# Channel attention on one core: statistics, maxima, first token loads and the weighted sum rearranged

### What does this kernel compute?

```python
def _L0_xattn_ref(q, k, v):                      # b=16, d=c=128, m=n=512
    h = 8
    qh = q.reshape(b * h, d // h, m)
    kh = k.reshape(b * h, d // h, -1)
    vh = v.reshape(b * h, c // h, -1)
    qk = jnp.einsum('bdm,bdn->bmn', qh, kh) / sqrt(d // h)
    sm = jax.nn.softmax(qk, axis=-1)
    return jnp.einsum('bmn,bcn->bcm', sm, vh).reshape(b, c, m)

x = x + jnp.tanh(g_xattn[0]) * _L0_xattn_ref(_layernorm(x), ctx, ctx)
x = x + jnp.tanh(g_ffn[0]) * _L0_ffn_ref(_layernorm(x), w1, w2, w3)
...
```

### Which lines change?

Six edits. The statistics of the next sequence are taken after four of a group's eight maxima and not after one. The maxima stay in fp32 and are turned by a matmul against 1/64 of the identity, so VectorE's scaling to fp16 goes; that matmul stands one unit later, with scores 13 units ahead. The weighted sum takes 512 columns at a time in every second unit, not 256 in each. The sums of the first four sequences are loaded and inverted in the middle of the stage, as 128x128 and not 32x512; their rows and inverses are loaded five and four groups before the end. The constants of three of the four key stacks are filled by GpSimd, as pairs of fp16 in fp32. The loads are split into functions that the token block calls too.

```diff
-            pool.tensor_copy(T["ident_half"][:, :], T["ident32"][:, :])...
+            pool.tensor_scalar(T["ident_64th"][:, :], T["ident32"][:, :], 1.0 / 64.0, None, ALU.mult)...
+    SUMS_AT = 12
-    ROWS_AT = 3
-    AHEAD = 14
+    ROWS_AT = 4
+    AHEAD = 13
...
+        def minus_64(eng, i, done):
+            pair = struct.unpack("<f", struct.pack("<ee", -64.0, -64.0))[0]
+            flat = ks[i][:, :, :].rearrange("p h m -> p (h m)").bitcast(F32)
+            for a in range(2):
+                ins = eng.memset(flat[64 * a + 32:64 * a + 64, :], pair)
+            ins.then_inc(done, 1)
...
-                if g == G - 3:
+                if g > 0:
+                    store_mix(g - 1)
+                if g == SUMS_AT:
                     tokens.load_sums(sp, 0, sums)
-                if g == G - 2:
+                if g == SUMS_AT + 5:
+                    tokens.store_inverse(sp, 0, sums)
+                if g == G - 5:
                     sp.wait_ge(heads.pieces_ready, B)
                     for par in range(2):
                         sp.wait_ge(pieces_out[par], 64 * (B // 2))
-                    tokens.load(sp, 0, sums)
-                if g > 0:
-                    store_mix(g - 1)
+                    tokens.load_rows(sp, 0)
+                if g == G - 4:
+                    tokens.load_inverse(sp, 0)
...
         def _(pool):
+            for i in range(1, 4):
+                minus_64(pool, i, more_keys_ready)
+            pool.wait_ge(more_keys_ready, 3)
...
+                    if s == 0 and g >= 2:
+                        dve.wait_ge(st_ready, use_rows(g - 2) + 1)
                     dve.tensor_reduce(both, sps[s % 2][:, :, :], AX, ALU.max).then_inc(s_used, 1)
-                if s1 == STEP:
-                    dve.wait_ge(s_used, g * STEP + STEP)
-                    dve.tensor_scalar(m2[g % 2][:, :], mx[g % 2][:, :], 1.0 / 64.0, None, ALU.mult).then_inc(m2_ready, 1)
-
-            for i in range(4):
-                for a in range(2):
-                    ins = dve.memset(ks[i][64 * a + 32:64 * a + 64, :, :], -64.0)
-                ins.then_inc(keys_ready, 1)
+            minus_64(dve, 0, keys_ready)
             for g in range(G):
-                reduces(g, 0, 1)
+                reduces(g, 0, 4)
                 b = g // 2 + 2
                 if g % 2 == 1 and 3 <= b < B:
                     heads.ln_stats(dve, b, b % 2, b // 2)
-                reduces(g, 1, STEP)
-            tokens.invert(dve, 0, sums)
+                if g == SUMS_AT + 3:
+                    tokens.invert(dve, 0, sums)
+                reduces(g, 4, STEP)
...
-                pe.transpose(stp[u % BANKS][:, :].bitcast(FP16)[0:16, 0:P], m2[g % 2][:, :], T["ident_half"][:, :])...
+                pe.matmul(stp[u % BANKS][0:16, 0:P], mx[g % 2][:, :], T["ident_64th"][:, :], start=True, stop=True)...
...
                 for j in range(4):
-                    ins = pe.matmul(mix_ps[32 * j:32 * j + 2 * R, cols], vt[b % 2][:, t, :, 4 * (g % 2) + j],
-                                    ex[2 * t + j % 2][:, j // 2, cols], start=(r == 0), stop=(t == 3), skip_group_check=True)
+                    ins = pe.matmul(mix_ps[32 * j:32 * j + 2 * R, :], vt[b % 2][:, t, :, 4 * (g % 2) + j],
+                                    ex[2 * t + j % 2][:, j // 2, :], start=(t == 0), stop=(t == 3))
...
-                    if g * STEP + s >= LAG:
-                        mix(g * STEP + s - LAG)
-            for k in range(G * STEP - LAG, G * STEP):
-                mix(k)
+                    k, half = divmod(g * STEP + s - LAG, 2)
+                    if k >= 0 and half == 0:
+                        mix(k)
+            mix(G * 4 - 1)
```

More of the change, by code:

```diff
@@ L11 @@
 import math
+import struct
 from contextlib import ExitStack
@@ L268, in _ @@
             pool.tensor_copy(T["ident16"][:, :], T["ident32"][:, :]).then_inc(T["ident_ready"], 1)
-            pool.tensor_copy(T["ident_half"][:, :], T["ident32"][:, :]).then_inc(T["ident_ready"], 1)
+            pool.tensor_scalar(T["ident_64th"][:, :], T["ident32"][:, :], 1.0 / 64.0, None, ALU.mult).then_inc(T["ident_ready"], 1)
             pool.memset(diag[:, :, :], 0.0).then_inc(diag_ready, 1)
@@ L579, in channel_attention_block @@
         ex = [sb(f"exp{s}", [P, 2, D], F32) for s in range(STEP)]
-        sums = sb("sums", [32, D], F32)
+        sums = sb("sums", [P, P], F32)
         mixed = [sb(f"mixed{i}", [P, D], F32) for i in range(2)]
         mx = [sb(f"maxima{i}", [P, 16], F32) for i in range(2)]
-        m2 = [sb(f"maxima_half{i}", [P, 16], FP16) for i in range(2)]
         mt = [sb(f"maxima_rows{i}", [16, P], FP16) for i in range(2)]
@@ L593, in channel_attention_block @@
         ones_ready = sem("stack_constants_ready")
-        keys_ready = sem("stack_constants_ready_by_vector")
+        keys_ready = sem("first_keys_cleared")
+        more_keys_ready = sem("keys_cleared")
         pieces_out, stack_in = heads.pieces_out, heads.stack_in
@@ L597, in channel_attention_block @@
         s_used = sem("scores_used")
-        m2_ready = sem("maxima_half_ready")
         mt_in = [sem(f"maxima_in{i}") for i in range(4)]
@@ L613, in use_rows @@
         def use_rows(g):
-            return 17 * (g - 1) + 9 if g > 0 else 0
-        assert ROWS_AT == 3
+            return 17 * (g - 1) + 3 + 2 * ROWS_AT if g > 0 else 0
+        def minus_64(eng, i, done):
[4 more added lines that the diff above has]
+            ins.then_inc(done, 1)
         @block.sync
@@ L631, in load_stack @@
                 sp.wait_ge(pieces_out[b % 2], (b // 2) * 64 + 64)
-                if g < 4:
-                    sp.wait_ge(keys_ready, g + 1)
+                if g == 0:
+                    sp.wait_ge(keys_ready, 1)
+                elif g < 4:
+                    sp.wait_ge(more_keys_ready, g)
                 else:
@@ L774, in rows_of_maxima @@
                 u = use_rows(g)
-                pe.wait_ge(m2_ready, g + 1)
+                pe.wait_ge(s_used, g * STEP + STEP)
                 wait(pe, st_used, u + 1 - BANKS)
-                pe.transpose(stp[u % BANKS][:, :].bitcast(FP16)[0:16, 0:P], m2[g % 2][:, :], T["ident_half"][:, :]).then_inc(st_ready, 1)
+                pe.matmul(stp[u % BANKS][0:16, 0:P], mx[g % 2][:, :], T["ident_64th"][:, :], start=True, stop=True).then_inc(st_ready, 1)
             def scores_t(g, s):
@@ L790, in mix @@
             def mix(k):
-                g, r = divmod(k, STEP)
-                t, cols = r // 2, slice(256 * (r % 2), 256 * (r % 2) + 256)
+                g, t = divmod(k, 4)
                 b = g // 2
-                if r == 0:
+                if t == 0:
                     pe.wait_ge(mix_used, g + 1)
@@ L798, in mix @@
                         pe.wait_ge(vt_in[b % 2], (b // 2) * 16 + 16)
-                if r % 2 == 0:
-                    pe.wait_ge(st_used, use_t(g, 2 * t + 1, 1) + 1)
+                pe.wait_ge(st_used, use_t(g, 2 * t + 1, 1) + 1)
                 for j in range(4):
-                    ins = pe.matmul(mix_ps[32 * j:32 * j + 2 * R, cols], vt[b % 2][:, t, :, 4 * (g % 2) + j],
-                                    ex[2 * t + j % 2][:, j // 2, cols], start=(r == 0), stop=(t == 3), skip_group_check=True)
-                if r % 2 == 1:
-                    ins.then_inc(mix_ready, 1)
+                    ins = pe.matmul(mix_ps[32 * j:32 * j + 2 * R, :], vt[b % 2][:, t, :, 4 * (g % 2) + j],
+                                    ex[2 * t + j % 2][:, j // 2, :], start=(t == 0), stop=(t == 3))
+                ins.then_inc(mix_ready, 1)
             pe.wait_ge(ones_ready, 2)
@@ L841, in max_rows @@
                     act.wait_ge(mt_in[(g - 2) % 4], ((g - 2) // 4) * 32 + 32)
-                act.activation(mt[g % 2][:, :], stp[u % BANKS][:, :].bitcast(FP16)[0:16, 0:P], ACT.Copy).then_inc(st_used, 1)
+                act.activation(mt[g % 2][:, :], stp[u % BANKS][0:16, 0:P], ACT.Copy).then_inc(st_used, 1)
             def copy_mix(g):
@@ L891, in load_sums @@
         rows = self.dram["mix"][bass.ds(it * self.TT, self.TT)].rearrange("b q (j r) m -> (b q j) r m", j=4)
-        sp.dma_start(sums[:, :], rows[:, 16, :]).then_inc(self.sums_in, 16)
+        sp.dma_start(sums[:, :], rows[:, 16, :].rearrange("h (c m) -> h c m", c=4)).then_inc(self.sums_in, 16)
     def invert(self, dve, it, sums):
@@ L896, in invert, with rows_of, store_inverse, load_rows @@
         dve.reciprocal(sums[:, :], sums[:, :]).then_inc(self.inverted, 1)
-    def load(self, sp, it, sums):
-        TT = self.TT
-        tok = lambda n: self.dram[n][bass.ds(it * TT, TT)]
+    def rows_of(self, n, it):
+        return self.dram[n][bass.ds(it * self.TT, self.TT)]
+    def store_inverse(self, sp, it, sums):
         sp.wait_ge(self.inverted, it + 1)
-        sp.dma_start(tok("inv").rearrange("b h m -> (b h) m"), sums[:, :]).then_inc(self.inv_out, 16)
+        sp.dma_start(self.rows_of("inv", it).rearrange("b h (c m) -> (b h c) m", c=4), sums[:, :]).then_inc(self.inv_out, 16)
+    def load_rows(self, sp, it):
```

(12 more changed lines are left out.)

### What did one profiled run look like?

One profiled execution on the slowest core, in us unless ns is written; L12 is line 12 of the kernel. 1 busy time (PEld: TensorE's weight loads), 2 busy tenths in 40 slices (PEclk: granted clock), 3 DMA queues, 4 the chain that ended last, 5 costly groups with the idle time before them and its releaser, 6 DMA issues.

```text
span 1425.3 us, 21179 instructions
## 1 busy us (share of the span) xinstructions
PE 1167.1 (82%) x7318; PEld 486.3 (34%) x7318; DVE 965.4 (68%) x1417; ACT 658.0 (46%) x1511; POOL 448.3 (31%) x574
## 2 busy tenths in 40 slices
PE   5677759898889889398869898779897789896698
PEld 2344432222222222143334343334343334343343
DVE  7998879898889878323876614967416858217855
ACT  2233337787779769321652222742223632325621
POOL 3835402454554540322440022520023420124300
PEclk9899877999999989789979999979999989999899
DMA  4101023545555473610330000500000600000000
GB/s 152 37 8 30 1 86 100 161 118 154 141 149 140 137 155 86 124 36 1 83 69 1 3 32 0 121 30 0 34 0 8 113 30 1 32 0 16 1 1 30
DMA packets 89050, 86.20 MB, mean 60 GB/s; under 512 B 15958, under 2 KB 67430, under 8 KB 88934
## 3 DMA queue, kind: packets, MB, share of 16 engines
q1 hardware_dynamic: 78310, 78.45, 19.6%
q0 software_dynamic: 10624, 6.29, 3.3%
HBM read 65.17 MB, written 25.70 MB: 64 GB/s over the span
## 4 chain that ended last, share of the span: by engine, by line
PE 38%; DVE 10%; issue 5%; ACT 3%; POOL 1%; DVEq 0%; ACTq 0%; POOLq 0%
PE y_ps L1370 9%; PE a_ps L1394 6%; PE b_ps L1401 5%; PE a_ps L1515 4%; PE b_ps L1520 3%; ACT probs L1570 2%; DVE max L1234 2%; DVE masked L1226 2%; PE w_ps L1466 2%; PE a_ps L1462 1%; PE b_ps L1462 1%; DVE neg_max L1235 1%; PE b_ps L1437 1%; PE w_ps L1362 1%; PE a_ps L1419 1%
## 5 line engine op out<-in xcount | busy, mean ns | idle before, releaser
L834 ACT ACTIVATE exp<-score_t_ps 128x512 f32<-128x512 f32 x512 | 278.4, 598 | 76.7 <-PE score_t_ps L787 65.5
L731 DVE TENSOR_REDUCE maxima<-score_ps 128x2 f32<-128x1024 f32 x256 | 299.4, 1219 | 19.5 <-PE score_ps L769 19.1
L802 PE MATMUL mix_ps<-exp,v_t 128*32 128x256 f32 x2048 | 181.4, 429 | 1.0 <-ACT mixed L848 0.8
L1549 ACT ACTIVATE silu<-a_ps 128x512 f32<-128x512 f32 x116 | 69.3, 597 | 244.3 <-PE a_ps L1515 153.7
L386 PE MATMUL nf_acc<-w_step,w_diag 128*128 128x512 bf16 (+1 forms) x720 | 126.1, 340 | 54.4 <-DVE w_step L322 54.4
L1205 DVE TENSOR_TENSOR hidden<-b_ps,silu 128x512 f32<-128x512 f32 x44 | 30.4, 692 | 185.5 <-PE b_ps L1401 185.5
L769 PE MATMUL score_ps<-k_stack,q_stack 48*128 48x512 f16 x512 | 108.1, 418 | 37.5 <-DVE maxima L731 30.4
L322 DVE TENSOR_SCALAR w_step<-w_natural 128x704 bf16<-128x704 bf16 x312 | 120.9, 463 | 12.4 <-PE nf_acc L386 11.5
L1101 POOL TENSOR_TENSOR hidden_lo<-hidden,hidden_hi 128x512 f16<-128x512 f32 x44 | 50.9, 1156 | 232.9 <-ACT hidden_hi L1557 232.9
L1570 ACT ACTIVATE probs<-masked,neg_max 128x128 f32<-128x128 f32 x256 | 99.4, 390 | 50.4 <-DVE neg_max L1235 50.3
L787 PE MATMUL score_t_ps<-q_stack,k_stack 49*128 49x512 f16 x512 | 105.9, 409 | 10.1 <-ACT exp L834 6.3
(11 more groups left out here) (200 smaller groups left out, 2092.9 us busy)
## 6 DMA issues: line engine op xcount, KB each, us to landing
pieces_dram<-tile_rows SPq DMA_DIRECT2D x32, 256.0 KB, 2.5
mix_dram<-mixed SPq DMA_DIRECT2D x32, 256.0 KB, 2.2
q_stack<-pieces_dram SPq DMA_DIRECT2D x64, 96.0 KB, 2.2
k_stack<-pieces_dram SPq DMA_DIRECT2D x64, 96.0 KB, 2.3
e_w<-in_e_w POOLq DMA_DIRECT2D x24, 256.0 KB, 7.9
w_natural<-in_w SPq DMA_DIRECT2D x3, 1408.0 KB, 10.5
tile_rows<-in_x SPq DMA_DIRECT2D x16, 256.0 KB, 5.2
tile_rows<-in_ctx SPq DMA_DIRECT2D x16, 256.0 KB, 5.9
```

The costliest lines, as they stand in the source:

```text
L731: dve.tensor_reduce(both, sps[s % 2][:, :, :], AX, ALU.max).then_inc(s_used, 1)
L802: ins = pe.matmul(mix_ps[32 * j:32 * j + 2 * R, cols], vt[b % 2][:, t, :, 4 * (g % 2) + j], ex[2 * t + j % 2][:, j // 2, cols], start=(r = ...
L834: act.activation(ex[s][:, a, :], stp[u % BANKS][:, :], ACT.Exp, scale=0.25).then_inc(st_used, 1)
```

### What were the times without the change?

| | before |
|---|---|
| time, median of the runs | 1424.01 us (1421.42 to 1428.68) |
| the profiled execution | 1427.19 us, span 1425.3 us |
| granted TensorE clock, mean of the span | 0.909 |
| busy: PE, PEld, DVE, ACT, POOL | 1167.1, 486.3, 965.4, 658.0, 448.3 us |
| the largest group of each of ACT, DVE and PE | exponentials 278.4 us, maxima 299.4 us, weighted sum 181.4 us: all in the channel attention |

### What was predicted before the run?

The prediction had VectorE, ScalarE and TensorE running close together in the channel attention, VectorE leading. Stage 25, seam 15 and key fills 1 us made 41 us: 1424 - 41 = 1383 us, 8 times in 10 between 1364 and 1405 us.

### What happened to the run time?

Change in run time: +0.4%.

The changed kernel takes 1428.54 us (median of 16 runs, 1423.25 to 1439.74), the kernel before 1422.45 us on the same chip: a ratio of 1.004, with a 95% interval from 1.0021 to 1.0059. So it is slower by 6 us (0.4%), and 45 us slower than the 1383 us predicted.

The account below looks back on a forecast made before the run.

Parts of the forecast that it names:

- 25 us from the stage: Channel attention groups: less VectorE waiting for rows and no scaling, minus the fp32 turning, gives 25 us.
- 15 us from the seam: Channel attention's end to next block: early rows and inverses hide VectorE's and GpSimd's share, leaving a 3 us store; gives 15 us.
- 1 us from the start: Key stack constants: the changed fills add 1 us of gain.
- The rival to the prediction: Channel attention: 512-column sums starve ScalarE 0.43 us in each of 128 quarters, 55 us, for 1438 us; slower 0.05.
- The prediction's 20 us: Channel attention: statistics after three more maxima remove some 20 us of VectorE's 24.5 us wait for rows.
- 8 us for the scaling: VectorE in channel attention: scaling of 14.2 us and 1.1 us idle goes, of which 8 us counted as gain.
- 3 us for the turning: Channel attention: fp32 turning of the maxima costs 3 us, estimated as 0.1 us in each of 32 groups.

### Why was the prediction wrong?

The prediction added up 25 us from the stage, 15 us from the seam and 1 us from the start, for 1383 us, and put the cost of the wider weighted sum at nothing in that sum. The measured time is 1428.5 us, 6 us above the kernel before. Two steps failed: the weighted sum in one block cost 14 to 19 us, and the 25 us of the stage did not come even without that block. The seam came as forecast, and the start better. A quiet group, below, is one of the stage's 32 groups that nothing disturbs, measured from one send of maxima rows to the next; the prediction had it at 9.5 us, from a count of ScalarE's instructions, and it was 10.02 us.

**The main cause is the weighted sum in one block.** With it alone put back to 256 columns in every unit, the changed kernel took 1410.0 us and not 1428.5 us; with it alone changed, the kernel before took 1435.4 us and not 1421.7 us; and with the old narrow matmuls left in the new place, one block in every second unit, the time was 1432.4 us. So the place costs about 14 to 19 us, and the width no gain or loss that these times show. The step that failed here is the one that left this cost out of the sum and to a rival, with a chance of 0.05 for slower. One quiet unit of the kernel before, in its timeline (start us, length; in brackets the idle time before it and its releaser):

```profile
551.63 4.59 ACT L834 ACTIVATE exp<-score_t_ps 128x512 f32<-128x512 f32 x8
...
552.38 0.39 PE L787 MATMUL score_t_ps<-q_stack,k_stack 49*128 49x512 f16 x2
...
552.59 0.40 PE L769 MATMUL score_ps<-k_stack,q_stack 48*128 48x512 f16 x2
...
552.92 0.67 PE L802 MATMUL mix_ps<-exp,v_t 128*32 128x256 f32 x8
...
553.52 0.39 PE L787 MATMUL score_t_ps<-q_stack,k_stack 49*128 49x512 f16 x2
```

and two quiet units of the changed kernel:

```profile
567.57 1.10 PE L814 MATMUL mix_ps<-exp,v_t 128*32 128x512 f32 x8
568.60 0.39 PE L801 MATMUL score_t_ps<-q_stack,k_stack 49*128 49x512 f16 x2
...
568.82 0.38 PE L783 MATMUL score_ps<-k_stack,q_stack 48*128 48x512 f16 x2
569.08 2.22 ACT L845 ACTIVATE exp<-score_t_ps 128x512 f32<-128x512 f32 x4 [0.48 <-PE score_t_ps L801]
...
569.73 0.39 PE L801 MATMUL score_t_ps<-q_stack,k_stack 49*128 49x512 f16 x2 [0.53 <-ACT exp L845]
569.96 0.38 PE L783 MATMUL score_ps<-k_stack,q_stack 48*128 48x512 f16 x2
...
570.27 1.10 PE L814 MATMUL mix_ps<-exp,v_t 128*32 128x512 f32 x8
```

Before, turned scores (those of which ScalarE takes the exponential) come every 1.14 us (552.38 to 553.52), and ScalarE does eight exponentials, those of four units, in 4.59 us without a gap. After, two units take 2.70 us (567.57 to 570.27) and not 2.28 us, although TensorE has less to do. The block of 1.10 us lets ScalarE run through the three banks of turned scores and wait 0.48 us; after it TensorE fills the banks faster than ScalarE empties them and waits 0.53 us in its turn. That the depth of the buffer decides it is read from these rows and not shown by a run. The Trainium skill's page "PSUM — Partial Sum Buffer" gives eight banks of 2 KiB in a partition (section "Specifications (TRN2)"). The kernel's tiles take all eight by that page (four for the scores, three, one for the weighted sum); no run here tried another split.

**The rival to the prediction had the mechanism and nearly the price of a quarter, not the total.** By it ScalarE loses 0.43 us in each of the 128 quarters of the groups' sums, 55 us. By the rows above a quarter, which is two units, takes 0.42 us more. That this fits is in part luck: the 0.43 us was read as the length of a piece, but it is the mean of one of eight overlapping matmul instructions; the pieces take 0.67 and 1.10 us. A quiet group grew by 1.54 us (10.20 us with the sum put back, 11.74 us with the block), 48 us over 31 groups. But only 18 us of that reach the time, because in the groups with loads the engines were waiting anyway: with the block alone added, the wait before the statistics fell from 24.5 to 3.7 us with the statistics in their old place. The stops had also cost more than their waits. In the kernel before, after VectorE had waited 3.9 us for rows and TensorE 3.5 us for VectorE, the granted clock was 0.50 from 376 to 382 us, and a unit took 1.98 us and not 1.14 us. In stretches of 50 us from 300 to 500 us the granted clock was 0.93 to 0.97 in the kernel before and in the changed one with the sum put back, and 1.00 with the block.

**The stage's 25 us: not there without the block either.** With the sum put back and all the rest changed, the time was 1410.0 us, 27 us above the prediction. In that trace the start and the stretch from the last send of maxima rows to the next block are 3.5 and 16.6 us shorter than before, but the 31 groups between are 8.5 us longer, 364.1 and not 355.6 us, where the prediction had 25 us less. (With the statistics alone moved they took 336.7 us.) Quiet groups make up 5.6 of the 8.5 us and disturbed ones 2.9 us. Of the waits the prediction had counted VectorE's for rows alone. That one fell, from 24.5 to 8.4 us, but TensorE's wait for the maxima rows rose from 1.7 to 24.3 us, and a wait of 8.4 us for the values of a sequence came. Which edits make the maxima rows late was not isolated; their turning, which now stands one unit later and leaves less time for them to land, is a candidate.

**Statistics later: right in kind, and lost in the whole change.** The prediction's 20 us were measured as 14 us when this part alone was done to the kernel before (1409.5 against 1423.8 us). There too TensorE's wait for the maxima rows rose, to 16.4 us. In the whole change the block left little of this wait to remove, and without the block the stops for maxima rows and values took its place.

**The scaling and the fp32 turning: no gain.** The prediction counted 8 us for the scaling that goes from VectorE, less 3 us for the turning. But with the old weighted sum and all the other parts of the change, a quiet group takes 10.20 us where it took 10.02 us, and VectorE's wait for scores rises from 19 to 61 us: it does not set the pace there, so what was taken from it gained nothing. The 14.2 us of scaling were no even cost either: half of the 32 took 0.175 us or less, the longest 1.28 us. The 3 us for the turning were an estimate that no row showed; in the changed kernel the turning keeps TensorE busy for 13.3 us and not 7.1 us. Neither part was run alone, and what costs the 0.18 us was not isolated; the wait for the copy of the weighted sum, 0.8 us before and 10.2 us in that run, is one candidate.

**The seam: right, and paid for inside the stage.** The prediction had 15 us here, by loading the first tokens' rows and inverses ahead of the stage's end. In the kernel before, the last weighted sum, the first product with the inverses and the start of the next block stand far apart:

```profile
582.41 1.10 PE L802 MATMUL mix_ps<-exp,v_t 128*32 128x256 f32 x16 [0.20 <-ACT exp L834]
588.97 5.82 POOL L917 TENSOR_TENSOR tile_rows<-tile_rows 128x512 f32<-128x512 f32 x4 [60.65 <-DMA tile_rows<-inv_sums_dram]
...
602.11 3.83 POOL L1077 MEMSET k_diagonal<- 128x2048 f32 x2 [2.29 <-POOLq L571]
```

In the changed kernel they don't:

```profile
605.40 3.12 PE L814 MATMUL mix_ps<-exp,v_t 128*32 128x512 f32 x16
...
611.70 3.83 POOL L1097 MEMSET k_diagonal<- 128x2048 f32 x2 [17.05 <-POOLq L573]
```

From the end of the last weighted sum to the next block it is 18.6 us before (583.5 to 602.1) and 3.2 us after (608.5 to 611.7), so 15.4 us. But the prediction took the loads to be free inside the stage, and they weren't. SyncE's queue and TensorE, in the timeline of the changed kernel:

```profile
547.25 0.40 SPq L919 DMA_DIRECT2D tile_rows<-in_x  x1
547.70 4.05 SPq L922 DMA_DIRECT2D tile_rows<-mix_dram  x8
551.79 0.43 SPq L635 DMA_DIRECT2D v_t<-in_ctx_v  x1
...
563.31 1.95 PE L814 MATMUL mix_ps<-exp,v_t 128*32 128x512 f32 x8 [6.75 <-issue]
```

The values of the next sequence, 256 KB, were issued behind 2 MB of token rows and landed after 11.4 us, at 563.2 us; the weighted sum that needs them went on at 563.3 us. TensorE had waited 6.75 us, ScalarE 8.5 us and VectorE 9.1 us, and this group took 21.79 us and not 11.74 us. With the values alone issued first, that group took 15.44 us, and the time fell by 3.7 us, within the spread. The profile names no releaser ("issue"), so the landing time of every tile that the instruction reads has to be looked up. The Trainium skill's page "DMA: Bandwidth & Descriptors" says that descriptors of one ring are consumed in order (section "Queues, rings and completion order"); the trace agrees, with 11.4 us behind the rows, 5.1 us ahead of them and 3.0 us where nothing stood in front.

**The start** was worth more than the 1 us counted: the first maxima rows are sent 3.6 us earlier, and VectorE, which fills one key stack and not four, makes its first maximum at 198.5 us and not at 202.3 us.

The sum by the traces: 3.6 us gained up to the first maxima rows, 26.4 us lost over 31 groups, 13.2 us gained from the last rows to the next block, and 2.9 us less in the rest: there the three later inversions of sums, now 128x128 too, take VectorE 2.8 us and not 10.0 us, but that they make up the 2.9 us isn't shown. Together it is 6.7 us slower, as the spans are (1425.3 and 1432.0 us).

### What carries over to other kernels?

Where an in-order engine feeds another through a shallow buffer, try its side work in pieces no longer than the buffer holds, even if larger pieces cost it less time: here the engine's busy time for the sum was 179 us in small pieces and 148 us in large ones, and the time with the large ones was 18.5 us longer. Take the time of an undisturbed repetition and the excess of the disturbed ones apart, and ask which of the two an edit changes: an edit that slows every repetition hides the waits that another edit removes, so their gains don't add. A stop can cost more than its wait, where the granted clock is lower after it. When loads are moved earlier to hide them, look at what is queued behind them.

### What was unexpected of the hardware?

The granted clock was higher in the slower kernel: 1.00 and not 0.97 from 450 to 500 us, with TensorE 39 and not 44 us busy in 50. It fell before the longest wait: it was 1.00 until 553 us and 0.50 (1.2 GHz, the lower of its two levels) from 554 to 566 us, and before it fell TensorE had waited 1.46 us for maxima rows (549.6 to 551.0 us) and gone on. The first weighted sum after the wait of 6.75 us took 1.95 us where the same eight instructions took 1.10 us otherwise.

The matmuls in fp32 stand in the trace as two instructions each: 32 turnings of maxima as 64 (292 ns each), where the 32 in fp16 were 32. The turning so kept TensorE busy for 13.3 us and not 7.1 us.

VectorE's fill of 32 partitions took 0.91 us for 1024 fp16 elements, and 0.55 us for the same bytes as 512 fp32 elements (1.11 us for two).
